# A three-layer graph kernel: the lookup of positions in layer 1 moves behind a step's products and sums

## The edit

In layer 1 three things change their place. ScalarE makes the signs (`sides`) ahead of a step's `columns(g + 2)`, where it made them behind. TensorE multiplies the step's pair of tiles (`find`, twice, with the waits on `row_ready`) behind the own products, where it did so between the gathered and the own products. VectorE picks the step's pair behind both `finish`, where it picked behind both `scan`. The waits inside `find`, `pick`, `sides` and `turn_back` stay as they are.

```diff
@@ ScalarE
                         for g in range(NG):
+
+                            if layer == 1 and g % 2 and IN_1 + (g + 1) // 2 < NG:
+                                sides(IN_1 + (g + 1) // 2)
                             if g + 2 < NG:
                                 columns(g + 2)
-                            if layer == 1 and g % 2 and IN_1 + (g + 1) // 2 < NG:
-                                sides(IN_1 + (g + 1) // 2)
                             if more and g + 2 >= NG:
                                 keep_rows(g - 1)
                             activate(g)
@@ TensorE, products(g)
                             product(y_ps[m], b, 0, m, True).then_inc(v_ready[layer], 1)
-                        if layer == 1 and IN_1 + g // 2 < NG:
-
-                            pe.wait_ge(row_ready[0], NG)
-                            if g >= 2:
-                                pe.wait_ge(row_ready[1], g - 1)
-                            for j in range(2):
-                                find(2 * IN_1 + g, j)
                         pe.wait_ge(i_ready[layer], g + 1)
                         pe.wait_ge(*pen_in_of(layer, g))
@@
                             product(z_ps[m], b, 1, m, True)
                             nc.tensor.matmul(z_ps[m][:, :], ones_r[:, :], pen[:, b, :], start=False, stop=True).then_inc(z_ready[layer], 1)
+                        if layer == 1 and IN_1 + g // 2 < NG:
+
+                            pe.wait_ge(row_ready[0], NG)
+                            if g >= 2:
+                                pe.wait_ge(row_ready[1], g - 1)
+                            for j in range(2):
+                                find(2 * IN_1 + g, j)
@@ VectorE
                             for m in range(KD):
                                 scan(g, m)
-                            if layer == 1 and IN_1 + g // 2 < NG:
-                                for j in range(2):
-                                    pick(2 * IN_1 + g, j)
                             if g + 1 < NG:
                                 lows(g + 1)
                             for m in range(KD):
                                 finish(g, m)
+                            if layer == 1 and IN_1 + g // 2 < NG:
+                                for j in range(2):
+                                    pick(2 * IN_1 + g, j)
```

## What the kernel has to compute

```python
h = x
for l in range(3):
    xi, xj = h[src], h[dst]
    e = relu((xj - xi) @ thetas[l].T + xi @ phis[l].T)
    agg = segment_max(e, src, num_segments=N)
    agg = where(agg < -1e30, 0.0, agg)
    mu, var = agg.mean(axis=0), agg.var(axis=0)
    h = relu((agg - mu) * rsqrt(var + 1e-5) * gammas[l] + betas[l])
out = layernorm(x + h, axis=-1)
```

## The kernel as it stood

| what | value |
| --- | --- |
| time, median of 3 runs (lowest to highest) | 2222.25 us (2216.97 to 2234.72) |
| time of the profiled execution / its span | 2222.37 us / 2220.5 us |
| TensorE matmul busy | 1894.8 us, 85% |
| TensorE weight load busy | 1356.9 us, 61% |
| VectorE busy | 1766.8 us, 80% |
| ScalarE busy | 1557.8 us, 70% |
| GpSimd busy | 980.7 us, 44% |
| DMA | 618.42 MB, 278 GB/s |
| from 760 to 1060 us (layer 1): TensorE, VectorE, ScalarE | 270.1, 247.6, 242.4 us of 300 |
| from 1170 to 1300 us (layer 2): TensorE, VectorE, ScalarE | 130.0, 127.5, 123.2 us of 130 |

### Its profile

The page is one execution under the profiler, slowest core; times in us unless marked ns, Lnnn a source line. Parts: engine busy times, 40 slices in busy tenths (PEclk is TensorE's granted clock), DMA queues, the critical chain, the costliest instruction groups (busy, mean ns, idle before and its releaser), DMA issues. The chain is left out here.

```text
span 2220.5 us, 31742 instructions
## 1 busy us (share of the span) xinstructions
PE 1894.8 (85%) x9263; PEld 1356.9 (61%) x9297; DVE 1766.8 (80%) x4900; ACT 1557.8 (70%) x3187; POOL 980.7 (44%) x1003
## 2 busy tenths in 40 slices
PE   1289999999869998888969999978888989999874
PEld 0167778778757777777858888854444444444343
DVE  7868889888758888888869999977777777777732
ACT  0045555555547878888859999968888888888854
POOL 0267777777734433444256666602222222222256
PEclk9989999999979999999989999989999999999998
DMA  1188888878756767767667777749999999999983
GB/s 32 51 327 280 275 282 287 283 269 292 264 187 205 237 230 236 238 229 238 216 203 233 230 234 232 230 178 393 418 415 417 413 414 411 405 417 407 401 306 127
DMA packets 213327, 618.42 MB, mean 278 GB/s; under 512 B 31652, under 2 KB 91413, under 8 KB 212772
## 3 DMA queue, kind: packets, MB, share of 16 engines
q1 hardware_dynamic: 166116, 490.78, 60.0%
q0 software_dynamic: 47040, 125.62, 16.8%
HBM read 335.59 MB, written 283.58 MB: 279 GB/s over the span
## 5 line engine op out<-in xcount | busy, mean ns | idle before, releaser
L461 POOL DMA_INDIRECT fresh<-agg_rows,gat_pos x392 | 397.9, 1015 | 441.9 <-issue 303.0
L711 PE MATMUL v_ps<-x_high,w_high 128*128 128x512 f32 x1176 | 484.9, 412 | 2.0 <-DVE x_low L1035 2.0
L1284 PE MATMUL sum_ps<-xb,ident 128*128 128x512 f32 (+1 forms) x784 | 411.5, 607 | 64.1 <-ACT xb L1381 38.8
L713 PE MATMUL v_ps<-x_high,w_low 128*128 128x512 f32 x1176 | 464.9, 395 | 0.0
L712 PE MATMUL v_ps<-x_low,w_high 128*128 128x512 f32 x1176 | 464.6, 395 | 0.0
L1047 DVE TENSOR_TENSOR_SCAN top<-mask,top,v_ps 128x512 f32<-128x512 bf16 x294 | 376.0, 1280 | 96.0 <-PE v_ps L713 86.2
L1381 ACT ACTIVATE xb<-sum_ps,shiftb,rstdb 128x256 f32<-128x256 f32 (+1 forms) x784 | 371.9, 569 | 60.0 <-DVE shiftb L1357 60.0
L1263 POOL DMA_INDIRECT out_dram<-slot,put_src x168 | 165.7, 987 | 550.9 <-SPq L1207 268.4
L1343 DVE BATCH_NORM_STATS2 bstatsb<-sum_ps 128x6 f32<-128x256 f32 (+1 forms) x784 | 272.0, 415 | 5.2 <-remote 2.6
L1284 PEld LDWEIGHTS sum_ps<-xb,ident 128*128 128x128 f32 (+1 forms) x784 | 139.8, 190 | 219.8 <-issue 103.6
L1035 DVE TENSOR_TENSOR x_low<-x_full,x_high 128x1024 fp32r<-128x1024 f32 x196 | 238.8, 1218 | 23.9 <-ACT x_high L553 20.5
(11 more groups left out here) (198 smaller groups left out, 2866.4 us busy)
## 6 DMA issues: line engine op xcount, KB each, us to landing
xb<-in_x_dram SPq DMA_DIRECT2D x130, 768.0 KB, 10.4
out_dram<-xb SPq DMA_DIRECT2D x130, 768.0 KB, 10.5
agg_cols<-agg SPq DMA_DIRECT2D x147, 512.0 KB, 3.5
agg_rows<-rows SPq DMA_DIRECT2D x98, 512.0 KB, 5.4
own<-agg_cols SPq DMA_DIRECT2D x98, 512.0 KB, 5.3
own_rows<-own SPq DMA_DIRECT2D x49, 512.0 KB, 7.5
own_f<-agg_cols SPq DMA_DIRECT2D x49, 512.0 KB, 10.0
slot<-own_rows SPq DMA_DIRECT2D x42, 512.0 KB, 10.7
```

The source lines that it names most:

```text
L461: nc.gpsimd.indirect_dma_start(to[:, g % FILLS, j, :], None, from_[:, :], bass.IndirectOffsetOnAxis(ap=places[:, t:t + 1], axis=0)).then_i ...
L711: nc.tensor.matmul(to[:, :], w_high[:, s, k, out_m], x_high[:, b, s, k, :], start=(start and k == 0), stop=False)
L713: ins = nc.tensor.matmul(to[:, :], w_low[:, s, k, out_m], x_high[:, b, s, k, :], start=False, stop=((one and s == 1 or not one and s == 0) ...
L1284: nc.tensor.matmul(to, ident[0:np_, 0:np_], xb[0:np_, n % NX, q:q + 2, :].rearrange("p r d -> p (r d)"), start=True, stop=False)
```

## Expected

The prediction took layer 1 as bound by one loop over all engines, with turn_back behind the late picks: 44 steps, each 1.28 us longer, add 56 us to 2222, giving 2278, stated as 2280 us, between 2258 and 2304.

## Timing with the edit

The kernel now needs 2.0% more time.

The changed kernel takes 2272.65 us (median of 4 runs, 2268.34 to 2273.62) against 2227.47 us for the kernel before (4 runs, 2216.97 to 2234.72). The ratio is 1.0203, with a 95% interval of 1.0154 to 1.0252: about 2% slower, 45 us. The forecast was 2280 us, between 2258 and 2304.

What follows compares the result with a forecast made beforehand.

Steps and rivals of the forecast that it cites:

- 2.0 us wait for the signs: TensorE before the find matmuls of every second step: 31.9 us for 16 waits, which the new order takes away.
- about 1.0 us a step: Layer 1: claimed worth, by itself, of putting signs ahead of the columns and finds behind the own products.
- The new wait: TensorE in layer 1: its work done some 2.5 us earlier, it waits for the picks in every step.
- the loop: Layer 1 step: products, scans, picks, lows, finishes and turn_back to the next products, summing to 10.49 us.
- ScalarE's work: ScalarE's chain through keep_rows in a layer 1 step, said to still fit in 10.65 us.
- handovers between engines: Layer 1 step: some 0.15 us, an estimate, added to the 10.49 us sum to give 10.65 us.
- The step before: Layer 1 of the kernel before: 32 steps in 300 us, taken as 9.37 us each.
- 44 steps times 1.28, 56 us: Steps 0 to 43 of layer 1: each gets 10.65 - 9.37 = 1.28 us longer, 56 us in all.
- a kernel before of 2222 us: Whole kernel before the change: the 2222 us to which the forecast added 56 us.

## Afterwards

### Why the prediction was right

**The main cause.** The slowdown of 45 us comes from VectorE's picks, which read positions out of the bank `row_ps`, standing behind the low parts and the sums. TensorE's `turn_back`, which turns sums into rows through the same bank, may overwrite it only when the picks of the same step have read it, and the next gathered products come behind `turn_back` on TensorE. That makes the whole step of both engines one chain, 10.47 us long, where the steps of layer 1 took 9.54 us in the mean before. With only the picks put back behind the scans, the changed kernel took 2210.43 instead of 2272.65 us and TensorE's wait for them fell from 2.0 to 0.35 us a step; with only the picks moved, the kernel before went from 2233.08 to 2284.36 us (one run). With the picks left last and `turn_back` put behind the gathered products instead, the step was 9.93 us and the time 2238.27 us (one run); the late picks then hold the step by another way, through ScalarE's `keep_rows` and columns.

**The gain of the early signs is real and masked, but the prediction credited it to two moves.** The prediction said that TensorE's 2.0 us wait for the signs in every second step would go, and that early signs and late finds (TensorE's multiplications that fill `row_ps` for the picks) were worth about 1.0 us a step by themselves. The wait did go: 41.8 us of waits in layer 1 became none. With early signs as the only change the kernel took 2171.95 us, a ratio of 0.9724 (0.9678 to 0.9771), and every step was 8.33 us, 1.2 us less than the mean before, with TensorE busy all the time from 760 to 1060 us. With signs and finds both moved and the picks left behind the scans, the step was 9.17 us, only 0.4 us less than before. In the whole change TensorE reaches `turn_back` earlier and only waits there, 86.6 us in 43 steps.

**Late finds cost, and the prediction had them as harmless.** It counted only the removal of the wait for signs on TensorE. With early signs and the picks behind the scans, late finds gave steps of 9.17 us where early finds gave 8.33, since VectorE then stands 1.4 us a step before the finds. In the changed kernel this price does not show, because the finds are done some 1.7 us before VectorE gets to the picks; so this miss did not touch the time that was forecast.

**The new wait and the loop were read rightly.** The prediction added up the step from the rows of the kernel before, 10.49 us, with `turn_back` behind scans, lows, sums and picks. Measured are 10.45 to 10.48 us in the steps at full clock. With the picks moved ahead of the sums the step lost 1.20 us, and 1.20 us is what the sums take: so the chain runs through them. ScalarE's work was said to fit in the step, and it did: ScalarE still waits 1.6 us for `turn_back` in the step that was looked at. The loop held because TensorE kept its matmuls in the order of the program: no gathered product ran ahead of the waiting `turn_back`, and the first one started 0.82 us behind it. The Trainium skill, "PSUM — Partial Sum Buffer", section "Engine vs sequencer instructions", says that a weight load may overlap matmuls in flight, but that matmuls start and complete in program order; this case's trace agrees.

**One term should have been zero, and the mean came out by luck.** The prediction added an estimated 0.15 us for handovers between engines and so took the step as 10.65 us. No run shows such a term: the handovers are already inside the distances from start to start, as 10.47 against 10.49 us shows. The mean step of the changed kernel was 10.65 us all the same, because five of the 42 steps fell under a lowered TensorE clock and took 1.57 us more each, 0.19 us a step, which the prediction did not have.

**The step before was taken too short.** The prediction took 9.37 us as the mean step of the kernel before, from 32 groups of turning matmuls (those of `turn_back`) in 300 us. From `turn_back` of step 1 to that of step 43, 42 steps took 400.8 us, 9.54 us each. Counting groups in a stretch counts up to one interval too many: the 32 first matmuls of the groups span only 293.27 us, 31 intervals of 9.46; two of the four steps at a lowered clock lay outside the stretch. So 44 steps times 1.28, 56 us, was forecast, and 42 steps brought 1.11 each, 46.7 us. Layer 1 also came to its step 1 3.4 us earlier than before, which was not forecast.

**The time is closer than the slowdown.** The forecast of 2280 us is 7 us above the measured time, but it stood for 58 us over a kernel before of 2222 us, and 45 us were measured over 2227.47 us: the higher value of the kernel before hides 5 of 13 us.

### What to carry to other kernels

A wait that an engine loses in one place is a gain only if no other chain through its next instruction is as long: add up, start to start, the whole loop from one instruction to the same one a step later, through every buffer that is read late. A consumer moved to the end of an engine's step also moves whatever must wait for its buffer, and everything that stands behind that in program order. When a change has several moves, time each alone: here one of three was worth 2.8% by itself (2171.95 against 2233.08 us), and the late picks took it away again (2272.65 us with them, 2210.43 us without).

### What the runs showed of the hardware

TensorE's clock was lowered in single steps of layer 1, at a cost of 1.57 us each (12.04 against 10.47 us in the kernel after). The stretches around one of them in the kernel after (columns: stretch, its length, busy time of TensorE's matmuls, its weight loads, VectorE, ScalarE, GpSimd, then granted clock, share of DMA and GB/s):

```profile
872.00:874.00 2.00, 0.51 (x5) 0.27 (x3) 2.00 (x6) 1.44 (x2) 0.75 (x1) 1.00 0.62 175
874.00:876.00 2.00, 1.48 (x11) 1.36 (x12) 0.34 (x3) 0.38 (x1) 1.39 (x3) 0.95 1.01 369
876.00:878.00 2.00, 2.00 (x6) 1.61 (x5) 0.09 (x1) 2.00 (x4) 1.64 (x2) 0.50 1.00 336
878.00:880.00 2.00, 2.00 (x8) 1.55 (x7) 1.23 (x2) 1.97 (x5) 0.00 (x0) 0.70 0.79 299
880.00:882.00 2.00, 2.00 (x10) 1.67 (x9) 2.00 (x2) 1.97 (x7) 0.00 (x0) 1.00 0.00 0
```

TensorE was idle for 2.01 us, until 874.52 us; from about 876 to 879 us the granted clock was 0.50, the lower of the two levels (1.2 instead of 2.4 GHz), while it worked without a gap. The Trainium skill, "TensorE: Matmul & The Clock Gate", section "What's actually happening", says that a gate passes half or all of the clock's pulses by how busy the engine has been; the two levels, 0.50 and 1.00, agree. Not every wait of 2.0 us led to it: in the kernel after, 5 of 42 steps were about 12.04 us long, 85.3 us apart (the granted clock was 0.71 or 0.72 over 5 or 6 us at each of the other four, and 1.00 in the 72 us looked at between one and the next), in the kernel before 4, with the picks alone moved 10 (12.03 to 12.08 us; around the one that was looked at, from 918 to 924 us, the granted clock was 0.72). In the four kernels in which no wait of TensorE in these steps was longer than 1.2 us (early signs alone, picks behind the scans, picks ahead of the sums, `turn_back` later) there was none in 42 steps. This suggests that the longer waits bring them about; that was not tried apart from the change of the step and is not shown. It is a small part of the outcome: one such step more after than before, 1.6 of 45 us.
